# Row normalisation and rounding moved to ScalarE, ternary weights by comparison and sign, and a new order

### What is the reference?

```python
# x: (16, 128, 256) f32; ctx_512: (16, 128, 64) f32
x = x + xattn0(layernorm(x), ctx, ctx)          # A: 32 query heads, 8 key/value heads, depth 8
x = x + moe(layernorm(x), bias, gate, w1..sw3)  # B: sigmoid scores, top 2 of 8 experts (256-128-256), one shared
x = x + xattn1(layernorm(x), ctx, Wq, Wkv, Wout)  # C: 16 heads of depth 16, causal
x = x + ffn1(layernorm(x), w1, w2)              # D: 256-1024-256

def activation_quant(x):
    scale = 127.0 / clip(max(abs(x), -1), 1e-5)
    return clip(round(x * scale), -128, 127) / scale
def weight_quant(w):
    scale = clip(mean(abs(w), -1), 1e-5)
    return clip(round(w / scale), -1, 1), scale
def bitlinear(x, w):
    w_q, scale = weight_quant(w)
    return einsum('bsd,hd->bsh', activation_quant(x), w_q) * scale
ffn1 = lambda x, w1, w2: bitlinear(gelu_tanh(bitlinear(x, w1)), w2)
```

### Which lines change?

Mean and variance stay on VectorE; GpSimd adds epsilon, takes the power and forms -mean x rstd in three one-column operations, and ScalarE forms the rows as `Identity(x * rstd + shift)`. Both roundings of stage D (add and subtract 12582912) become two ScalarE operations each, and the clip at 127 is dropped. A ternary weight is made as `(2|w| - scale > 0) * sign(w)`: Abs and Sign on ScalarE, the subtraction on GpSimd, comparison and product on VectorE; reciprocals of the scales and GpSimd's multiply, clip and round are gone. The second half of |w| has a buffer of its own, so the load of the second weights waits only for the signs of the first. w1T, w3T and f1T are laid out in DRAM so that they are read in 1 KB pieces, and f1T only after the first keys have come in. The first stack of keys is read back on ScalarE's DMA queue, the other three on SyncE's. The lists of all five engines are ordered anew.

```diff
@@ scratch buffers
-        f1, f2 = zbuf, zbuf[:].rearrange("p c (k d) -> p (c k) d", d=D)
-        w_abs = PC[:, 8:16, :].rearrange("p h t -> p (h t)")
-        wrec = g2
+        f1 = f2 = zbuf
+        w_abs = [PC[:, 8:16, :].rearrange("p h t -> p (h t)"), g2[:]]
...
@@ new helper: keys read back, used by sync (Kr/1 to Kr/3) and scalar (Kr/0)
+        def read_keys(eng, i):
+            eng.wait_ge(S["ones_out"], 16)
+            eng.wait_ge(S["kpA_out"], 32 * (i + 1))
+            for c in range(2):
+                for row, n in STACK:
+                    first = (3 - n) * HD0
+                    rows = n * HD0 if n > 1 else KROWS - first
+                    to = c * HALF + row * HD0
+                    eng.dma_start(KA[to:to + rows, i, :, :], parts_kA[i, c, first:first + rows, :]).then_inc(KA_in[i], 16)
...
@@ scalar
+            def in_rows(dst, name):
+                return act.dma_start(dst[:].rearrange("p c (q n) -> p (c q) n", n=D), a[name].rearrange("k p n -> p k n"))
+
             def W(s, t, u, j):
                 if j == 0:
-                    whole(f1[:], "f1T").then_inc(w_in["D1"], 16)
+                    act.wait_ge(S["ksrc_in"], 16)
+                    in_rows(f1, "f1T").then_inc(w_in["D1"], 16)
...
             def S1(s, t, u, j):
                 if j == 0:
                     act.wait_ge(w_in["D1"], 16)
-                else:
-                    act.wait_ge(S["f1_half"], 1)
-                op(w_abs, f1[:, j, :], ACT.Abs).then_inc(S["f1_abs"], 1)
+                op(w_abs[j], f1[:, j, :], ACT.Abs, scale=2.0).then_inc(S["f1_abs"], 1)
+                op(f1q[:, j, :], f1[:, j, :], ACT.Sign).then_inc(S["f1_sign"], 1)
 
             def S2(s, t, u, j):
                 if j == 0:
                     act.wait_ge(w_in["D2"], 16)
-                    act.wait_ge(S["f1_scale"], 1)
-                else:
-                    act.wait_ge(S["f2_half"], 1)
-                op(w_abs, zbuf[:, j, :], ACT.Abs).then_inc(S["f2_abs"], 1)
+                act.wait_ge(S["f1q"], j + 1)
+                op(w_abs[j], f2[:, j, :], ACT.Abs, scale=2.0).then_inc(S["f2_abs"], 1)
+                op(f2q[:, 4 * j:4 * j + 4, :].rearrange("p k d -> p (k d)"), f2[:, j, :], ACT.Sign).then_inc(S["f2_sign"], 1)
+
+
+            def normal(stage):
+                def part(s, t, u):
+                    s.wait(f"shift{stage}", t)
+                    op(xn[stage][u][:], X[:, t, :], ACT.Identity, scale=rstd[stage][:, t:t + 1],
+                       bias=shift[stage][:, t:t + 1]).then_inc(S[f"xn{stage}"], 1)
+                return part
...
+            def DX(s, t, u):
+                s.wait("qs1", t)
+                x = xn["D"][u][:]
+                chain(s, t, op(x, x, ACT.Identity, scale=qs1[:, 1:2], bias=round_to[:]))
+                op(yq[:], x, ACT.Identity, bias=round_from[:]).then_inc(S["yq"], 1)
...
             def D2(s, t, u):
                 s.wait("z", t)
+                s.before("gq", t)
+                if t == 0:
+                    act.wait_ge(S["f2q"], 2)
                 op(g2[:], z, ACT.Gelu_apprx_tanh).then_inc(S["g"], 1)
 
             def D2c(s, t, u):
                 s.wait("g2", t)
-                op(g2[:], g2[:], ACT.Identity, scale=qs2[u][:, 1:2], bias=round_to[:]).then_inc(S["gr"], 1)
+                if t == 0:
+                    act.wait_ge(S["kpA"], TILES // KCHUNK)
+                chain(s, t, op(g2[:], g2[:], ACT.Identity, scale=qs2[u][:, 1:2], bias=round_to[:]))
+                op(gq, g2[:], ACT.Identity, bias=round_from[:]).then_inc(S["gq"], 1)
...
@@ gpsimd
-            def normal(stage, read_by):
+            def normal(stage):
+                v, r = var[stage], rstd[stage]
+
                 def part(s, t, u):
-                    s.wait(f"var{stage}", t)
-                    g.tensor_tensor(rstd[stage][:, t:t + 1], var[stage][:, t:t + 1], half[:], ALU.pow).then_inc(S[f"rstd{stage}"], 1)
-                    s.before(read_by, t - 1)
-                    s.wait(f"rstd{stage}", t)
-                    g.tensor_scalar(xn[stage][u][:], X[:, t, :], mv[stage][:, t, 0:1], rstd[stage][:, t:t + 1],
-                                    ALU.subtract, ALU.mult).then_inc(S[f"xn{stage}"], 1)
+                    at = slice(t, t + 1)
+                    s.wait(f"mv{stage}", t)
+                    chain(s, t, g.tensor_tensor(v[:, at], mv[stage][:, t, 1:2], eps[:], ALU.add))
+                    chain(s, t, g.tensor_tensor(r[:, at], v[:, at], half[:], ALU.pow))
+                    g.tensor_scalar(shift[stage][:, at], mv[stage][:, t, 0:1], r[:, at], -1.0, ALU.mult, ALU.mult)\
+                        .then_inc(S[f"shift{stage}"], 1)
                 return part
 
 
-            def quarter(s, t, name, src, rec, dst):
-                chain(s, t, g.tensor_tensor(src, src, rec, ALU.mult))
-                chain(s, t, g.tensor_scalar(src, src, 1.0, -1.0, ALU.min, ALU.max))
-                g.tensor_scalar(dst, src, ROUND, ROUND, ALU.add, ALU.subtract).then_inc(S[name], 1)
-
             def SQ(s, t, u, j):
+                pool.wait_ge(S[("f1_scale", "f2_scale")[t]], 1)
                 if t == 0:
-                    c, half_of = j // 2, slice(j % 2 * BANK, (j % 2 + 1) * BANK)
-                    pool.wait_ge(S["f1_rec"], 4)
-                    pool.wait_ge(S["f1_abs"], 2)
-                    quarter(s, t, "f1q", f1[:, c, half_of], wrec[:, half_of], f1q[:, c, half_of])
+                    w, scale = w_abs[j], f1s[:]
                 else:
-                    pool.wait_ge(S["f2_rec"], 1)
-                    pool.wait_ge(S["f2_abs"], 2)
-                    k = slice(2 * j, 2 * j + 2)
-                    quarter(s, t, "f2q", f2[:, k, :], wrec[:, 0:D].unsqueeze(1).broadcast_to([P, 2, D]), f2q[:, k, :])
+                    w, scale = w_abs[j].rearrange("p (k d) -> p k d", d=D), f2s[:].unsqueeze(1).broadcast_to([P, 4, D])
+                g.tensor_tensor(w, w, scale, ALU.subtract).then_inc(S[("f1_over", "f2_over")[t]], 1)
...
-            def D2d(s, t, u):
-                s.wait("gr", t)
-                s.before("gT", t)
-                if t == 0:
-                    pool.wait_ge(S["kpA"], TILES // KCHUNK)
-                g.tensor_scalar(gq, g2[:], ROUND, 127.0, ALU.subtract, ALU.min).then_inc(S["gq"], 1)
...
@@ vector
             def scale_of(s, ps, scale, n, name):
-                v.tensor_scalar(scale, ps, 1.0 / n, 1e-5, ALU.mult, ALU.max).then_inc(S[name], 1)
+                v.tensor_scalar(scale, ps, 0.5 / n, 1e-5, ALU.mult, ALU.max).then_inc(S[name], 1)
...
-            def SR(s, t, u, j):
-                if t == 0:
-                    dve.wait_ge(S["f1_scale"], 1)
-                    part = slice(j * D, (j + 1) * D)
-                    v.reciprocal(wrec[:, part], f1s[:, part]).then_inc(S["f1_rec"], 1)
-                else:
-                    dve.wait_ge(S["f2_scale"], 1)
-                    dve.wait_ge(S["f1q"], 4)
-                    v.reciprocal(wrec[:, 0:D], f2s[:]).then_inc(S["f2_rec"], 1)
+
+            def SF(s, t, u, j):
+                over, sign, name = (("f1_over", "f1_sign", "f1q"), ("f2_over", "f2_sign", "f2q"))[t]
+                dst = (f1q[:, j, :], f2q[:, 4 * j:4 * j + 4, :].rearrange("p k d -> p (k d)"))[t]
+                dve.wait_ge(S[sign], j + 1)
+                dve.wait_ge(S[over], j + 1)
+                v.scalar_tensor_tensor(out=dst, in0=w_abs[j], scalar=0.0, in1=dst, op0=ALU.is_gt, op1=ALU.mult).then_inc(S[name], 1)
 
             def stats_of(s, t, stage):
-                chain(s, t, v.bn_stats(stats[stage][:], X[:, t, :]))
-                chain(s, t, v.bn_aggr(mv[stage][:, t, :], stats[stage][:]))
-                v.tensor_scalar(var[stage][:, t:t + 1], mv[stage][:, t, 1:2], EPS, None, ALU.add).then_inc(S[f"var{stage}"], 1)
+                chain(s, t, v.bn_stats(stats[stage][t % 2][:], X[:, t, :]))
+                v.bn_aggr(mv[stage][:, t, :], stats[stage][t % 2][:]).then_inc(S[f"mv{stage}"], 1)
...
             def DX(s, t, u):
-                x = xn["D"][u][:]
                 s.wait("xnD", t)
-                chain(s, t, quantise(s, t, x, qs1))
-                chain(s, t, v.tensor_scalar(x, x, qs1[:, 1:2], ROUND, ALU.mult, ALU.add))
-                v.tensor_scalar(yq[:], x, ROUND, 127.0, ALU.subtract, ALU.min).then_inc(S["yq"], 1)
+                quantise(s, t, xn["D"][u][:], qs1).then_inc(S["qs1"], 1)
...
@@ arrays
+    def rows_of(v):
+        return laid(v.reshape(DC, P, 4, D).transpose(0, 2, 1, 3), 4 * DC, P, D)
...
-        "w1T": laid(get["L0_ffn_w1"].transpose(2, 0, 1)[order], DC, P, E * HID),
-        "w3T": laid(get["L0_ffn_w3"].transpose(2, 0, 1)[order], DC, P, E * HID),
+        "w1T": rows_of(get["L0_ffn_w1"].transpose(2, 0, 1)[order]),
+        "w3T": rows_of(get["L0_ffn_w3"].transpose(2, 0, 1)[order]),
...
-        "f1T": laid(get["L1_ffn_w1"].T[order], DC, P, HF),
+        "f1T": rows_of(get["L1_ffn_w1"].T[order]),
...
```

(130 more changed lines are left out.)

168 lines of the change are left out of this document (39 added, 129 removed).

### Where does the old version spend its time?

How to read it: one execution, slowest core, us unless ns; L and a number is a source line. 1 busy time by engine, 2 the same in 40 slices (tenths; PEclk the granted TensorE clock), 3 DMA queues, 4 the chain that set the end, 5 groups by cost and what they waited for, 6 DMA issues and landing times.

```text
span 650.4 us, 10751 instructions
## 1 busy us (share of the span) xinstructions
PE 531.7 (82%) x3816; PEld 334.2 (51%) x3816; DVE 380.6 (59%) x865; ACT 335.4 (52%) x643; POOL 404.9 (62%) x506
## 2 busy tenths in 40 slices
...
GB/s 168 224 187 141 135 76 21 62 41 115 31 63 69 102 31 58 54 85 40 69 64 44 86 5 68 78 101 11 76 36 25 63 59 25 34 51 75 10 8 16
DMA packets 64140, 43.97 MB, mean 68 GB/s; under 512 B 36616, under 2 KB 57992, under 8 KB 64088
## 3 DMA queue, kind: packets, MB, share of 16 engines
...
## 4 chain that ended last, share of the span: by engine, by line
PE 42%; POOL 26%; ACT 13%; DVE 9%; issue 4%; DMA 4%; SPq 2%; POOLq 0%
PE big L633 14%; POOL gq L1102 6%; PE small L667 3%; PE small L613 2%; ACT PA L850 2%; PE small L570 2%; PE big L766 2%; PE small L752 2%; POOL xnB L1001 2%; PE big L704 2%; POOL PC L1090 2%; PE small L658 2%; DMA parts_qA<-QP 2%; PE big L709 2%; ACT L925 2%
## 5 line engine op out<-in xcount | busy, mean ns | idle before, releaser
L1188 DVE TENSOR_REDUCE neg_maxA<-big 128x8 f32<-128x1024 f32 x64 | 77.0, 1217 | 40.3 <-PE big L586 40.0
L850 ACT ACTIVATE PA<-big 128x1024 f32<-128x1024 f32 x64 | 64.1, 1027 | 35.9 <-PE big L601 35.6
L874 ACT ACTIVATE tB<-big,route_half 128x128 f32<-128x128 f32 x128 | 36.5, 368 | 85.5 <-PE big L633 85.5
L667 PE MATMUL small<-w2T,hTB 128*128 128x256 f32 x288 | 66.3, 384 | 1.0 <-ACT hTB L887 0.7
L1082 POOL TENSOR_TENSOR vB<-vB,route_c 128x512 f32<-128x512 f32 x32 | 33.3, 1039 | 52.4 <-DVE vB L1247 52.4
L633 PE MATMUL big<-w1T,xTB 128*128 128x512 f32 x128 | 63.6, 621 | 2.7 <-ACT PA L850 2.5
L1102 POOL TENSOR_SCALAR gq<-g 128x1024 bf16<-128x1024 f32 x16 | 58.1, 3630 | 12.4 <-ACT g L929 11.5
L633 PE MATMUL big<-w3T,xTB 128*128 128x512 f32 x128 | 61.3, 602 | 0.0
L667 PEld LDWEIGHTS small<-w2T,hTB 128*128 128x128 f32 x288 | 53.4, 190 | 10.0 <-ACT hTB L887 1.7
L1188 DVE TENSOR_REDUCE neg_maxC<-big 128x8 f32<-128x1024 f32 x32 | 38.9, 1219 | 20.1 <-PE big L709 20.1
L1090 POOL TENSOR_SCALAR_AFFINE_SELECT PC<-PC 128x1024 f32<-128x1024 f32 x32 | 34.8, 1096 | 23.9 <-ACT PC L850 23.8
...
## 6 DMA issues: line engine op xcount, KB each, us to landing
...
```

The source lines that it names most:

```text
L667: last = mm(ps[:, 0:D], hTB[:, e, :], w_2[:, e, :], start=(e == 0), stop=(e == NE - 1))
L850: return op(dst[:, 8 * j:8 * (j + 1), :], ps[:].rearrange("p (h t) -> p h t", t=P), ACT.Exp, scale=scale).then_inc(S[name], 1)
L874: ins = op(tB[:, (e0 + i) * HID:(e0 + i + 1) * HID], ps[:, i * HID:(i + 1) * HID], ACT.Tanh, scale=rt["half"][:, e0 + i:e0 + i + 1])
L1188: v.tensor_reduce(dst[:, 8 * j:8 * (j + 1)], ps[:].rearrange("p (h t) -> p h t", t=P), FREE, ALU.max, negate=True).then_inc(S[name], 1)
```

### What were the times without the change?

| | |
|---|---|
| median of three runs | 649.19 us (647.44 to 650.08) |
| the profiled execution | 652.12 us, span 650.4 us |
| TensorE matmul busy | 531.7 us (82%) |
| GpSimd busy | 404.9 us (62%) |
| VectorE busy | 380.6 us (59%) |
| ScalarE busy | 335.4 us (52%) |
| mean granted TensorE clock | 0.903 |
| TensorE waited for gq of GpSimd | 22.7 us in 10 waits |
| TensorE waited for xnB, xnA of GpSimd | 14.6 us in 11, 12.0 us in 2 |
| TensorE waited for yq of VectorE | 8.1 us in 4 |
| table loads of ScalarE | 30 of 1.28 us |

### What was predicted before the run?

The prediction took TensorE to bound the kernel. Gains of 9 us in the head, 9 in the middle and 7 in the tail gave 649 - 25 = 624 us, 8 times in 10 between 608 and 642.

### Faster or slower?

Change in run time: -5.4%.

The changed kernel took 616.52 us (median of four runs, 609.68 to 616.72) against 649.63 us before: a ratio of 0.9459, 95% interval 0.938 to 0.9538, 33 us faster. Its profiled execution took 616.37 us with a span of 614.6 us and a mean granted clock of 0.915, where it was 0.903.

The account below looks back on a forecast made before the run.

Parts of the forecast that it names:

- the middle: Stretch where TensorE works 180.7 of 200 us: shorter roundings and rows on ScalarE were to gain 9 us over 400 us.
- the tail: End of the kernel: two exposed quantisers at 2.4 us, normalisation and first rounding about 1 us each for two tiles, 7 us.
- most of this was already hidden: Middle: most of TensorE's waits for quantised rows (22.7 us) and stage B's rows (14.6) was called hidden, leaving 9 us.
- The head: Start of the kernel: a subtraction per half replaces GpSimd's weight rounding (46 to 63, 85 to 107 us), gaining 9 us.
- The first quantiser's rounding: Tail: first rounding counted as a gain of about 1 us for each of two tiles, within the tail's 7 us.
- The rival: Middle: in-order ScalarE waits on GpSimd and its own roundings; ten more table loads; 45 us lost, about 665 us; slower 0.08.

### Why was the prediction right, and where it was not?

The direction was right and 616.5 us lies in the range of 608 to 642; the gain was 33 us where 25 were forecast, and its parts were shared out wrongly: too little for the middle, too much for the tail. That the total came as near as it did is partly luck.

- **The main cause is the second rounding of the second quantiser.** It is a 128x1024 operation that took 3.63 us on GpSimd and takes 1.15 us on ScalarE. Put on ScalarE alone, in the old order, it brought the kernel from 650.2 to 628.1 us, two thirds of the gain. Put back on GpSimd alone in the changed kernel, it gave 650.9 us, as before the change. It isn't that GpSimd was freed for other work: with this move alone, TensorE's waits for GpSimd's other operations fell only from 40.8 to 37.3 us. The move also takes a handoff from ScalarE to GpSimd out of the path; its part was not separated.
- **The step that failed: "most of this was already hidden", with 9 us for the middle.** TensorE's 22.7 us of waits for these rows were already what was not hidden. In the middle its idle time fell by 19.9 us. With this rounding moved alone, it fell there by 12.6 us, waits for the rounding by 18.5 and the span by 23.7; TensorE's busy time also fell, by 8.2 us, with the mean granted clock at 0.921 for 0.903. The sum had no term for that; in the changed kernel as a whole the busy time fell by 2.7 us.
- **The head came out near, but not by the step that the forecast named.** 9 us were forecast for the shorter ternary weights. In the first 110 us TensorE's idle time fell by 10.6 us, from 43.8 to 33.2. The new weights alone, in the old order, brought it only to 40.0; they made the kernel 6.6 us faster, but TensorE's idle time in the whole span fell by only 0.9 us and its busy time by 5.9. The new order with the new weights and loads, but with rows and roundings on their old engines, brought it to 32.1. So most of the head's gain is that of the order and the loads, which the sum had no term for and which were not tried apart.
- **The tail was too large:** 7 us forecast, 2.8 measured. The prediction took a row on ScalarE at 0.39 us, from copies; it took 0.60. From the variance to a finished row it was 0.15 + 0.56 + 1.23 = 1.94 us and became 0.20 + 0.55 + 0.26 + 0.60 = 1.61 us, with one handoff more. The first quantiser's rounding was counted as a gain too; it took 0.56 + 0.37 = 0.93 us on VectorE and takes 0.60 + 0.51 = 1.11 us on ScalarE. The Trainium skill, ScalarE: Activation LUTs, "What ACT_TABLE_LOAD costs", gives 186 ns + 0.833 ns an element and 93 ns for each per-partition operand, so an estimate by it is 0.585 us for such a row and 1.13 us for the rounding; the traces agree with 0.60 and 1.15.
- **Moving the rows paid nothing in the new order.** The changed kernel with its rows back on GpSimd took 612.3 us, against 616.5 with overlapping intervals. TensorE was idle for 87.6 and 85.6 us. The rows alone in the old order were not tried.
- **The rival, a ScalarE that serves in order and hands its waits on, is real but smaller.** All operations moved in the old order took 639.2 us, 11 us more than the second rounding alone, though the cheaper weights were in it. TensorE's waits on GpSimd were 7.8 us there for 37.3, those on ScalarE 68.9 for 27.4. The rival's ten more table loads did not come: 28 in the changed kernel, 30 before. Its price was also added up wrongly: 649 - 25 + 45 is 669 us, not 665.
- **As a whole the order pays only with the fast rounding.** The new order on the old engines took 653.4 us: what it gained in the head it lost again in the middle, where TensorE was idle for 59.8 us for 48.8. How its part divides from the 1 KB pieces and the key stacks on two queues was not tried; and since the rows and the first quantiser were put into the old order by the times of the old trace, a better place for them might cost less than those 11 us. In the same way the rounding, put back on GpSimd, had its place by the times of the other engine.
